# Layer-norm loads of x: three chunks of lead instead of one in a pre-norm attention and mixture-of-experts kernel

## The diff under test

Before a group's head-by-head work, the loads of the next group's first three chunks are issued, where it was the first one. After chunk `cl` has been stored, the load of chunk `cl + 3` of the next group is issued, where it was `cl + 1`. Number and size of the transfers, the four buffers and the waits of `load_ln` are as they were.

```diff
     for g in range(NG):
         if g + 1 < NG:
-            load_ln((g + 1) * G)
+            for cl in range(3):
+                load_ln((g + 1) * G + cl)
         for c in range(g * G, (g + 1) * G):
             sy.wait_ge(s.a_vm, 2 * (c + 1))
             sy.eng.dma_start(out=a.vmeans[c:c + 1, :], in_=a.vm_stage[0:1, :]).then_inc(s.d_vm, 16)
...
                 sy.eng.dma_start(out=t.x2_ch[c], in_=a.xo_sb[:, c % 2, :]).then_inc(s.d_x2[c % 2], 16)
-                if g + 1 < NG and cl < G - 1:
-                    load_ln((g + 1) * G + cl + 1)
+                if g + 1 < NG and cl + 3 < G:
+                    load_ln((g + 1) * G + cl + 3)
```

## What the kernel has to compute

```python
x = x + attn(layernorm(x))        # per chunk: softmax(q k^T) v  +  softmax(q kmeans^T, causal over chunks) vmeans
                                  # kmeans, vmeans: mean of k and v over each chunk of 128 tokens
y = layernorm(x)
x = x + sum_e combine[:, e] * (gelu(y @ w1[e] + b1[e]) @ w2[e] + b2[e]) + gelu(y @ ws1 + bs1) @ ws2 + bs2
```

## Where the time went without the edit

| what | value |
|---|---|
| time, median of 3 runs | 6574.77 us (6451.8 to 6656.7) |
| profiled execution, its own time | 6465.07 us |
| its span on the slowest core (core 1) | 6463.5 us; the 8 cores: 6092.0 to 6463.5 us |
| last cast of a weight: issued / median time to landing | 1321.1 us / 40.0 us |
| chain that ended last, shares | PE 59%, another core or an unknown queue 10%, DVE 8%, ACT 8%, DMA 7% |

### Profiler output for the unedited kernel

The page is one execution under the profiler, slowest core; times in us unless marked ns, Lnnn a source line. Parts: engine busy times, 40 slices in busy tenths (PEclk is TensorE's granted clock), DMA queues, the critical chain, the costliest instruction groups (busy, mean ns, idle before and its releaser), DMA issues.

```text
span 6463.5 us, 82470 instructions; the slowest of 8 cores (6092.0 to 6463.5 us)
## 1 busy us (share of the span) xinstructions
PE 4530.8 (70%) x27898; PEld 2718.8 (42%) x27898; DVE 992.5 (15%) x4682; ACT 1752.6 (27%) x5405; POOL 1033.8 (16%) x1119
## 2 busy tenths in 40 slices
PE   5412212634564475614899999989999989899999
PEld 2100101212222232213566666565656665666565
DVE  1211211033223314423000000000000000000000
ACT  3212212234444434312222222222222222222222
POOL 0000000000000000003000003333333333333332
PEclk9655555855675585556999999999999999999999
DMA  9999999950000000093111114323132323414100
GB/s 142 114 118 118 116 119 115 114 73 30 24 17 25 26 17 20 24 213 123 50 45 45 50 50 143 118 68 138 46 126 68 120 67 108 147 35 151 31 11 1
DMA packets 189794, 511.13 MB, mean 79 GB/s; under 512 B 104654, under 2 KB 105278, under 8 KB 166736
## 3 DMA queue, kind: packets, MB, share of 16 engines
q0 software_dynamic: 135712, 379.61, 31.8%
q1 hardware_dynamic: 53680, 126.26, 6.0%
HBM read 1113.04 MB, written 225.59 MB: 207 GB/s over the span
## 4 chain that ended last, share of the span: by engine, by line
PE 59%; another core or an unknown queue 10%; DVE 8%; ACT 8%; issue 7%; DMA 7%; DVEq 1%; ACTq 0%; SPq 0%; POOL 0%; POOLq 0%
PE ph L1052 25%; PE po L1065 24%; PE ps_mm L464 3%; DMA vmeans<-vm_stage 3%; PE ps_mm L552 3%; ACT ascr L308 3%; ACT aiscr L310 2%; DVE negmax L389 2%; DVE aiT_sb L408 1%; DMA acc<-x2d 1%; DVE recipA L393 1%; PE ps_mm L475 1%; DMA x_ln<-x 1%; ACT h_sb L767 1%
## 5 line engine op out<-in xcount | busy, mean ns | idle before, releaser
L1052 PE MATMUL ph<-xT,w1b 128*128 128x256 bf16 x14080 | 1658.7, 281 | 206.9 <-ACT h_sb L767 149.0
L1052 PEld LDWEIGHTS ph<-xT,w1b 128*128 128x128 bf16 x14080 | 1404.2, 101 | 446.3 <-issue 237.6
L1065 PE MATMUL po<-w2b,h_sb 128*128 128x512 bf16 x7040 | 1541.4, 380 | 59.0 <-issue 58.4
L767 ACT ACTIVATE h_sb<-ph,b1g 128x256 bf16<-128x256 f32 x1248 | 575.2, 473 | 1924.9 <-PE ph L1052 1771.2
L1065 PEld LDWEIGHTS po<-w2b,h_sb 128*128 128x128 bf16 x7040 | 689.2, 98 | 890.2 <-issue 75.9
L442 PE MATMUL ps_tr<-ident_sb,xn_sb 128*128 128x128 bf16 x256 | 51.4, 255 | 771.0 <-ACT ln1T L265 715.7
L668 POOL DMA_INDIRECT w1b<-w1s,widx x312 | 310.9, 997 | 1168.7 <-PE ph L1052 1102.0
L525 PE MATMUL ps_tr<-ident_sb,an_scr 128*128 128x128 bf16 x512 | 135.0, 264 | 448.3 <-DVE aiT_sb L408 432.1
L767 ACT ACTIVATE h_sb<-ph,bs1Ts 128x256 bf16<-128x256 f32 x512 | 242.1, 473 | 707.4 <-PE ph L1052 707.4
L668 POOL DMA_INDIRECT w2b<-w2s,widx x312 | 308.5, 989 | 767.5 <-PE po L1065 749.9
L442 PEld LDWEIGHTS ps_tr<-ident_sb,xn_sb 128*128 128x128 bf16 x256 | 24.2, 102 | 799.1 <-issue 792.7
(11 more groups left out here) (155 smaller groups left out, 3819.0 us busy)
## 6 DMA issues: line engine op xcount, KB each, us to landing
w1s<-w POOLq DMA_DIRECT2D x64, 1024.0 KB, 39.8
w2s<-w POOLq DMA_DIRECT2D x64, 1024.0 KB, 39.8
acc<-x2d SPq DMA_DIRECT2D x64, 512.0 KB, 5.8
x_ln<-x SPq DMA_DIRECT2D x32, 512.0 KB, 6.5
x_res<-x SPq DMA_DIRECT2D x32, 512.0 KB, 5.4
x2d<-xo_sb SPq DMA_DIRECT2D x32, 512.0 KB, 2.9
out<-acc SPq DMA_DIRECT2D x32, 512.0 KB
w1b<-ws POOLq DMA_DIRECT2D x8, 1024.0 KB, 47.5
```

What stands on the lines that cost most here:

```text
L767: en.activation(b.h_sb[:, hc, :], b.ph[n % 3][:, 0:IT], AF.Gelu, bias=bias, scale=1.0).then_inc(s.a_h, 1)
L1052: ins = en.matmul(b.ph[n % 3][:, 0:IT].rearrange("p (k t) -> p k t", k=2), b.w1b[:, j, fc * 512 + (hc % 4) * 128:fc * 512 + (hc % 4 + 1) * ...
L1065: ins = en.matmul(b.po[2 * k + hf][:], b.h_sb[:, hc, k * 128:(k + 1) * 128], b.w2b[:, j, (hc % 4) * E + hf * HF:(hc % 4) * E + (hf + 1) * HF],
```

## Forecast, written ahead of the run

The prediction took SyncE's queue, about 30 us a transfer and 90 us a chunk, to become the bound beside the casts. 290 - 70 - 50 + 50 = 220 us off 6575 gave 6350 us, 8 times in 10 between 6200 and 6480.

## Measured

The edit saved 3.3% of the run time.

| | kernel before | with the change |
|---|---|---|
| time, median | 6520.94 us | 6296.38 us |
| lowest time | 6451.8 us | 6237.6 us |
| ratio of the times, after to before | | 0.9665, 95% interval 0.9627 to 0.9703 |

The change makes the kernel 3.35% faster, some 216 us of 6451.8.

A forecast was written before the change was run, and what follows sets the result against it.

The forecast's parts named there:

- The load was issued too late: First group: each chunk stalls 68.67 us for a load issued only when the chunk before was stored; seven loads, 480 us.
- The queue becomes the bound: First group: SyncE's three transfers per chunk, about 30 us each, need 90 us against 49 of work; group ends 290 us earlier.
- The lead has to cover the landing: First group: two more chunks between a load's issue and its use cover a landing of 67.5 us.
- The terms given back: Second group: first mean row queues behind more loads, about 70 us lost; chunks run beside the casts, about 50 more.
- the lead hides 4.7 us a chunk: After the casts: a load costs 4.71 us per chunk; the lead hides that about eleven times, 50 us won.

## Review

### Why the prediction was right

**Outcome and main cause.** The forecast was 6350 us, 6200 to 6480, some 220 us won; measured were 6296.38 us and a ratio of 0.9665 (0.9627 to 0.9703), some 216 us won. The kernel is faster because, while the weights are cast, a load of x took 67.5 us to land and was issued only when the chunk before had been stored: the layer norm waited some 68 us in seven chunks of the first group. Issued three chunks ahead, the load no longer holds a chunk up for long; what is left is the wait for the residual's load, and the spacing of the chunks falls from 117 us to some 50 in the first three spacings and 92 in the next three. The first group ends 275.9 us earlier, 77.8 us are lost again in the second, 38.5 won in the third.

**The load was issued too late.** This was the prediction's first step, and it was right. With the lead of one chunk kept and only the residual loads moved to ScalarE's queue, the wait stayed at 66 us and the fastest core's time at 6074.8 us (6076.5 before). So the third transfer in the queue was not what held the chunks up.

**The queue becomes the bound, at 90 us a chunk, with the residual load as the wait.** Right: 92 us, and VectorE waits 235.7 us in all for residual loads in six of the first group's chunks. It was read from the landings before, 37.3, 67.5 and 96.9 us for a store and two loads issued together: one after another, 30 us apart. That this is one queue's limit and not that of the DMA engines was shown by moving the residual loads of the changed kernel to ScalarE's queue: the spacing fell to 50 to 62 us and the lowest time to 6027.35 us. A reader who had added up the seven waits of 68 us would have forecast some 480 us for the first group; 276 came. The forecast was 290 from seven spacings of 49, 49, about 90 four times, and 60; taken as listed they save some 300 us against seven of 117. Measured were 50, 49, 55, 92, 93, 92 and 79 us, with a wait of 26 us for the last chunk's residual load behind them: the queue filled one chunk later than forecast, and its backlog outlasted the layer-norm loads.

**The lead has to cover the landing.** The prediction said that two added chunks, a lead of three, cover it. A lead of two gave 6239.28 us beside 6237.6, and 11 us more on the fastest core: past the point where the queue never runs empty, more lead buys next to nothing.

**The terms given back were near in sum and wrong in kind.** The prediction took 70 us off for the second group's first mean row, now behind a store and three loads, and 50 more for chunks run beside the casts. The row's wait did grow, from 15.79 to 88.82 us. But the two are not separate losses: with two of the loads moved behind the mean rows, the row landed 61 us sooner, the chunks then waited 101 us instead of 44.7, and the group took 696.4 us instead of 704.4, all on one core. What is lost is what the queue has to carry until the casts end; the order only moves the place where it is felt. Measured, the second group gave back 77.8 us. This holds already some 19 us that its last four chunks won from the hidden loads (four times 4.7 us), so the loss itself was about 97 us against 120 forecast. By place, the 77.8 us show ahead of the head-by-head work: projections and mean rows took 263.4 us instead of 183.9, the head-by-head work 437.0 instead of 438.6. That the total of 220 us came so near is in part luck, as 276 for 290 and 97 for 120 err in opposite ways.

**Once the casts have ended, the lead hides 4.7 us a chunk.** Right: the third group is 38.5 us shorter (35.1 on core 7 alone), beside seven times 4.7, 33 us.

**What stays open.** The changed kernel's cores end attention up to 62 us apart in the profiled execution (2513.72 us on core 7, 2575.36 on core 1). Core 1's third and fourth groups took 529.8 and 460.9 us, against 509.4 and 440.7 on core 7, and core 0's nearly the same as core 1's; why was not followed, nor why the whole kernel gains 216 us where six cores end attention 220 to 238 earlier. Not tested is a lead of one with the layer-norm load on a queue of its own: as the load landed at 66.5 us behind a store at 37.1, and a load alone on ScalarE's queue at 37.0, the wait would be near 37 us instead of 68, an estimate from these rows.

### What to carry to other kernels

When a load waits beside a transfer stream that saturates the DMA engines, read two numbers from the trace before moving it: its time to landing, which the lead must cover, and the distance between the landings of transfers issued together, which is what the queue delivers. In this kernel the lead shortened a step only to the second number times the transfers per step (three times 30 us; 92 measured), and a further lead bought next to nothing. After that, putting part of the transfers on another issuing engine's queue was the next step, and in that order: without the lead it brought 2 us on the fastest core, with it 192.

### What the runs showed of the hardware

A transfer of 512 KB takes about 30 us of its queue beside the casts, and the same load lands in 4.7 us once they have ended. The DMA engines alternate between the two queues, packet by packet, which the changed kernel shows from 420 to 830 us, while SyncE's queue is full (packets, MB, share of 16 engines):

```profile
q0 software_dynamic: 1932, 42.21, 92.8%
q1 hardware_dynamic: 1934, 7.01, 6.6%
```

The two queues moved the same number of packets, 1932 and 1934; before the change, where the last of its three transfers landed 96.9 us after the issue in a spacing of 117, it was 1962 and 1447. A packet of the casts is 21.8 KB and takes 3.15 us of an engine (92.8% of 16 engines for 410 us, over 1932), one of SyncE's 3.6 KB and 0.22 us. The 7.01 MB are 13.4 transfers of 512 KB, so a transfer takes 1934 / 13.4 / 16 = 9 packets on each engine. If each waits for one packet of the casts, that is 9 x (3.15 + 0.22) = 30.3 us, an estimate from these rows, beside 30.7 measured (410 us for 13.4). The Trainium skill says the same of the engines (DMA: Bandwidth & Descriptors, Queues, rings and completion order): they take turns between queues, a whole packet at a time.

A second queue gets turns of its own. With a lead of one, on ScalarE's queue a residual load landed in 37.0 us while the store and the load on SyncE's queue kept their 37.1 and 66.5. With a lead of three and the residual loads on ScalarE's queue, from 420 to 830 us the casts moved 1890 packets, SyncE's queue 1889 and ScalarE's 880 beside them. The Trainium skill's page DMA: Bandwidth & Descriptors (Rules for kernel authors) says that spreading transfers over issuing engines doesn't help bandwidth. Here the two queues together carried 22.0 GB/s instead of 16.5 beside the casts, and the kernel's lowest time fell by 210 us; in this kernel the measurement decides against that rule.
